# One transformer layer on one core: the positions of the attention pipeline's items changed, and the head loop's back jump given a hint

**Profile.** The page is one execution under the profiler, slowest core; times in us unless marked ns, Lnnn a source line. Parts: engine busy times, 40 slices in busy tenths (PEclk is TensorE's granted clock), DMA queues, the critical chain, the costliest instruction groups (busy, mean ns, idle before and its releaser), DMA issues.

```text
span 2009.7 us, 33304 instructions
## 1 busy us (share of the span) xinstructions
PE 1901.3 (95%) x9090; PEld 1532.9 (76%) x9090; DVE 1575.7 (78%) x2831; ACT 1232.8 (61%) x2381; POOL 988.1 (49%) x907
## 2 busy tenths in 40 slices
PE   7999999999999999999999999999996699999998
PEld 5777777777777777777777777777774488888886
DVE  4888888788878878888888888888888566655553
ACT  4777777677767767777777777777776321122221
POOL 1556565656656655665665656565655332211110
PEclk9999999999999999999999999999997799999999
DMA  4011111112111101111111101111114455501100
GB/s 126 22 38 48 27 43 27 45 27 53 27 44 27 48 29 49 25 46 34 38 46 24 50 22 48 27 43 32 33 27 126 126 183 194 188 27 43 42 21 22
DMA packets 103035, 107.91 MB, mean 54 GB/s; under 512 B 16560, under 2 KB 73904, under 8 KB 100784
## 3 DMA queue, kind: packets, MB, share of 16 engines
q1 hardware_dynamic: 99824, 100.59, 17.5%
q0 software_dynamic: 1280, 4.20, 0.5%
q10 hardware_dynamic: 1728, 0.79, 0.2%
HBM read 80.25 MB, written 25.30 MB: 53 GB/s over the span
## 4 chain that ended last, share of the span: by engine, by line
PE 78%; DVE 8%; issue 6%; ACT 4%; DMA 2%; DVEq 0%; ACTq 0%; POOL 0%; SPq 0%; POOLq 0%
PE bank L777 8%; PE bank L779 7%; PE bank L778 7%; PE bank L843 6%; PE bank L808 6%; PE bank L809 5%; PE bank L810 5%; PE bank L845 5%; PE bank L844 5%; PE bank L1408 3%; PE bank L1409 3%; PE bank L1148 3%; PE bank L1149 3%; PE bank L1150 3%; PE bank L1392 2%
## 5 line engine op out<-in xcount | busy, mean ns | idle before, releaser
L521 POOL TENSOR_TENSOR lo_odd<-p_odd,p_hi 128x512 fp32r<-128x512 f32 (+1 forms) x352 | 394.4, 1132 | 338.4 <-ACT p_hi L537 147.1
L521 POOL TENSOR_TENSOR lo_even<-p_even,p_hi 128x512 fp32r<-128x512 f32 (+3 forms) x288 | 325.7, 1142 | 268.9 <-ACT p_hi L537 113.1
L688 DVE TENSOR_TENSOR top<-bank,top 128x512 f32<-128x512 f32 (+2 forms) x528 | 311.5, 590 | 126.1 <-ACT p_odd L537 71.2
L777 PE MATMUL bank<-x_hi,w_hi 128*128 128x512 f32 x768 | 321.8, 419 | 40.3 <-issue 14.6
L537 ACT ACTIVATE p_hi<-p_odd 128x512 fp32r<-128x512 f32 (+1 forms) x352 | 199.6, 567 | 187.0 <-PE bank L845 181.3
L779 PE MATMUL bank<-x_hi,w_lo 128*128 128x512 f32 x768 | 303.4, 395 | 0.0
L778 PE MATMUL bank<-x_lo,w_hi 128*128 128x512 f32 x768 | 302.7, 394 | 0.0
L843 PE MATMUL bank<-p_hi,v_hi 128*128 128x512 f32 (+3 forms) x640 | 253.8, 397 | 9.7 <-ACT z_raw L537 6.9
L537 ACT ACTIVATE p_hi<-p_even 128x512 fp32r<-128x512 f32 (+3 forms) x288 | 164.3, 571 | 142.8 <-PE bank L845 139.8
L808 PE MATMUL bank<-q_hi,k_hi 128*128 128x512 f32 (+3 forms) x640 | 236.5, 370 | 0.0
L845 PE MATMUL bank<-p_hi,v_lo 128*128 128x512 f32 (+3 forms) x640 | 235.7, 368 | 0.0
(11 more groups left out here) (122 smaller groups left out, 3991.0 us busy)
## 6 DMA issues: line engine op xcount, KB each, us to landing
rinv_all<-rinv_scratch SPq DMA_DIRECT2D x64, 256.0 KB, 3.7
z_scratch<-z_raw SPq DMA_DIRECT2D x64, 256.0 KB, 2.4
zt_raw<-z_scratch SPq DMA_DIRECT2D x16, 1024.0 KB, 4.8
x_raw<-in_xT SPq DMA_DIRECT2D x4, 1024.0 KB, 6.7
f_raw<-in_w SPq DMA_DIRECT2D x16, 256.0 KB, 3.8
f_raw<-in_w2T SPq DMA_DIRECT2D x16, 256.0 KB, 2.6
wo_raw<-in_wo SPq DMA_DIRECT2D x8, 512.0 KB, 3.4
x_t<-in_x SPq DMA_DIRECT2D x16, 256.0 KB, 4.9
```

The source lines that it names most:

```text
L521: pool.tensor_tensor(slot(s, n, True)[:, 0:w], slot(s, n)[:, 0:w], p_hi[:, n % PRING, 0:w].bitcast(F32), ALU.subtract).then_inc(lo_done, 1)
L777: nc.tensor.matmul(out[:], w_hi[:, col, c, :], x_hi[:, c, blk], start=(c == 0), stop=False)
```

**Starting point.**

| | before |
|---|---|
| median of three runs | 2011.52 us (2007.27 to 2011.81) |
| profiled execution | 2011.39 us, span 2009.7 us |
| TensorE matmul (PE) busy | 1901.3 us, 95% of the span |
| VectorE (DVE) busy | 1575.7 us, 78% |
| ScalarE (ACT) busy | 1232.8 us, 61% |
| GpSimd (POOL) busy | 988.1 us, 49% |
| mean granted clock of TensorE | 0.982 |
| chain that ended last | PE 78%, DVE 8%, issue 6%, ACT 4%, DMA 2% |

**Computes.**

```python
# x: 1 x 2048 x 512; W_Q, W_K, W_V: 16 x 512 x 128; W_O: 16 x 128 x 512; w1: 2048 x 512; w2: 512 x 2048
def _L0_attn_ref(x, W_Q, W_K, W_V, W_O, b_Q, b_K, b_V, b_O):
    q = jnp.einsum('bpd,hde->bphe', x, W_Q) + b_Q
    k = jnp.einsum('bpd,hde->bphe', x, W_K) + b_K
    v = jnp.einsum('bpd,hde->bphe', x, W_V) + b_V
    scores = jnp.einsum('bqhe,bkhe->bhqk', q, k) / ATTN_SCALE
    scores = jnp.where(causal, scores, IGNORE)
    attn = jax.nn.softmax(scores, axis=-1)
    z = jnp.einsum('bkhe,bhqk->bqhe', v, attn)
    return jnp.einsum('bqhe,hed->bqd', z, W_O) + b_O

def _L0_ffn_ref(x, w1, b1, w2, b2):
    h = jnp.einsum('bsd,fd->bsf', x, absmean_quant(w1)) + b1     # weights become -1, 0 or 1
    return jnp.einsum('bsf,df->bsd', jax.nn.gelu(h, approximate=False), absmean_quant(w2)) + b2

x = _layernorm(x + _L0_attn_ref(x, ...))
x = _layernorm(x + _L0_ffn_ref(x, ...))
```

**Change tried.** Positions move: scores begin at 9.75 instead of 9.0, the subtraction leads its product with the values by 4.25 tiles instead of 5.0, and all distances between an item and its producer come from one table, `AFTER`. `copy` follows `s` by 1.45 tiles instead of 0.4. A short unit on a ring bank may lie between 1.5 and 2.45 tiles into a projection unit of 3.33 tiles instead of 1.2 to 2.9, `tmax` is put 2.2 tiles behind the last scores instead of 1.2, and `diag` 1.9 tiles ahead of `shift` instead of 0.7. The number and the shape of the instructions that compute stay as they are. The head loop is made by `nc.Fori` with the engine named and `hint_back_edge=True`, instead of `eng.Fori`.

```diff
--- before.py
+++ after.py
@@ -40,7 +40,12 @@
 PRING = 4
 UNITS = ("q0", "k0", "q1", "k1", "q2", "k2", "q3", "v0", "v1", "k3", "v2", "v3")
 STEP = NT / len(UNITS)
-S_AT, LAG, LEAD = 9.0, 25.0, 5.0
+S_AT, LAG, LEAD = 9.75, 25.0, 4.25
+
+
+AFTER = dict(
+    copy=1.45, exp=1.2, hi=2.05, sum=1.2, lo=2.25, total=0.45, tsum=0.8, rinv=0.9, z=0.5, norm=1.2,
+    early=0.05, diag=1.9, tmax=2.2, top=0.55, after=0, vx=0, v=0.75, w0=1.5, w1=2.45, sep=0.2)
 
 
 def width(i):
@@ -81,16 +86,16 @@
     at, taken = {}, []
     for n, u in enumerate(UNITS):
         at[("unit", n)] = (n * STEP, n % 2)
-    small = {("vx", int(u[1])): (n + 1) * STEP + 1.2 for n, u in enumerate(UNITS) if u[0] == "v"}
-    small.update({("tmax", g): S_AT + ENDS[g] - 1 + 1.2 for g in range(GROUPS)})
+    small = {("vx", int(u[1])): (n + 1) * STEP + AFTER["vx"] for n, u in enumerate(UNITS) if u[0] == "v"}
+    small.update({("tmax", g): S_AT + ENDS[g] - 1 + AFTER["tmax"] for g in range(GROUPS)})
     for key, pos in sorted(small.items(), key=lambda x: x[1]):
         while True:
             n, rest = int(pos // STEP), pos - int(pos // STEP) * STEP
-            if rest < 1.2:
-                pos = n * STEP + 1.2
-            elif rest > 2.9:
-                pos = (n + 1) * STEP + 1.2
-            if all(abs((pos - t + NT / 2) % NT - NT / 2) >= 0.5 for t in taken):
+            if rest < AFTER["w0"]:
+                pos = n * STEP + AFTER["w0"]
+            elif rest > AFTER["w1"]:
+                pos = (n + 1) * STEP + AFTER["w0"]
+            if all(abs((pos - t + NT / 2) % NT - NT / 2) >= AFTER["sep"] for t in taken):
                 break
             pos += 0.2
         taken.append(pos)
@@ -118,33 +123,34 @@
         put((n + 1) * STEP, "unit", n)
         if u[0] == "v":
             put(at[("vx", int(u[1]))][0], "vx", int(u[1]))
-            put(at[("vx", int(u[1]))][0] + 0.3, "v", int(u[1]))
+            put(at[("vx", int(u[1]))][0] + AFTER["v"], "v", int(u[1]))
     for i, (g, kt) in enumerate(TILES_IN):
         pos = S_AT + i
         put(pos, "s", i)
-        put(pos + 0.4, "copy", i)
-        put(pos + LAG - LEAD, "sub", i)
-        put(pos + LAG - LEAD + 0.9, "exp", i)
-        put(pos + LAG - LEAD + 1.3, "hi", i)
-        put(pos + LAG - LEAD + 2.25, "lo", i)
+        put(pos + AFTER["copy"], "copy", i)
+        post = pos + LAG - LEAD
+        put(post, "sub", i)
+        put(post + AFTER["exp"], "exp", i)
+        put(post + AFTER["hi"], "hi", i)
+        put(post + AFTER["lo"], "lo", i)
         put(pos + LAG, "pv", i)
     for g in range(GROUPS):
         for eng, js in sum_plan(g):
-            put(S_AT + first_tile(g) + js[-1] + LAG - LEAD + 1.2, "sum", g, eng, js)
+            put(S_AT + first_tile(g) + js[-1] + LAG - LEAD + AFTER["sum"], "sum", g, eng, js)
         last = S_AT + ENDS[g] - 1
         top = at[("tmax", g)][0]
         put(top, "tmax", g)
-        put(top + 0.1, "top", g)
-        use = max(top + 1.0, S_AT + first_tile(g) + LAG - LEAD - 0.5)
-        put(use - 0.7, "diag", g)
+        put(top + AFTER["top"], "top", g)
+        use = max(top + AFTER["after"], S_AT + first_tile(g) + LAG - LEAD - AFTER["early"])
+        put(use - AFTER["diag"], "diag", g)
         put(use, "shift", g)
-        end = last + LAG - LEAD + 1.2
-        put(end + 0.1, "total", g)
-        put(end + 0.5, "tsum", g)
-        put(end + 0.9, "rinv", g)
-        put(end + (0.9 if g else 2.5), "spread", g)
-        put(last + LAG + 0.2, "z", g)
-        put(max(last + LAG, end + 0.9) + 2.5, "norm", g)
+        end = last + LAG - LEAD + AFTER["sum"]
+        put(end + AFTER["total"], "total", g)
+        put(end + AFTER["tsum"], "tsum", g)
+        put(end + AFTER["rinv"], "rinv", g)
+        put(end + (0 if g else 1.6) + AFTER["rinv"], "spread", g)
+        put(last + LAG + AFTER["z"], "z", g)
+        put(max(last + LAG, end + 0.9) + AFTER["norm"], "norm", g)
     for n, pos in enumerate((26.0, 36.0, 43.0)):
         put(pos, "split", n)
     for n, pos in enumerate((5.0, 8.0, 10.0)):
@@ -387,7 +393,7 @@
 
         run(Head(None, 0), first_frame())
         run(Head(None, 1), frame(False, False))
-        with eng.Fori(Head.LEAST, H - 2, 2) as h:
+        with nc.Fori(Head.LEAST, H - 2, 2, engines=(eng.engine,), hint_back_edge=True) as h:
             run(Head(h, 0), frame(False, False))
             run(Head(h, 1), frame(False, False))
         run(Head(None, H - 2), frame(False, False))
```

**Estimate beforehand.** The prediction took TensorE to set the head loop's pace, so only its waits counted. From 2011.5 us it took off 20 for the jumps and 15 for the order, added 2 for depth: 1978 us, between 1960 and 1995.

**Outcome.** Change in run time: -4.1%.

| | before | after |
|---|---|---|
| median | 2011.32 us | 1927.21 us (1926.8 to 1929.19, 4 runs) |
| ratio | | 0.9588, 95% interval 0.9571 to 0.9605 |
| span of the profiled execution | 2009.7 us | 1925.4 us |
| PE / DVE / ACT busy | 95 / 78 / 61% | 97 / 82 / 63% |
| chain: PE, DVE, issue, ACT | 78, 8, 6, 4% | 91, 4, 2, 1% |

The account below looks back on a forecast made before the run.

Parts of the forecast that it names:

- The jump: Head loop's back edge: five jumps cost TensorE 23 us in all; announced, each still costs half a microsecond; 20 us gained.
- The order: Short units in the head loop: TensorE's waits for row-maximum and subtractions, 23 us over 16 heads, 15 counted as gained.
- The totals' wait stays: TensorE's wait of 3.3 us for the totals remains, as their copy leads the transposes by 0.35 tiles, not 0.4.
- The deeper pipeline: The pipeline gets 0.75 tiles deeper, at 2.3 us a tile, which costs 2 us back at the end.
- The other side: Later copies make full ScalarE and VectorE release three score banks late: 40 us lost against 20, 2031 us; slower given 0.05.

**Why the prediction was wrong in size and right in direction.**

The main cause: in the order before, ScalarE came too early to items that wait for TensorE. `hi` stood 0.3 tiles behind the product that frees its buffer, the copy 0.4 tiles behind its scores, and `hi` waited 242.8 us in 1100. Each stop held up the items behind it that were ready: VectorE stood 89 us in 1100 at its running maxima for late copies (2 us after the change), its subtractions, diagonals and totals came late with them, and TensorE waited for these at its short units. The new order puts `hi` 1.8 and the copy 1.45 tiles behind TensorE and spaces the short units more widely; it alone, without the hint, brings 2010.4 to 1931.8 us. Three runs show the parts. `hi` moved later by itself, beside the hint, brought 1991.4 down to 1959.7 us. The changed kernel with the copy put back by itself, and with it VectorE's maximum, which has the same position, took 1996.2 us instead of 1927.2. With the spacing of the short units put back it took 1967.0. The way from ScalarE over VectorE to TensorE is read from the waits in the traces; no run moved VectorE's items alone.

- **The jump: 20 us forecast, by itself right.** The forecast took the pause of 3 us at each jump, and the slow matmuls behind it, as saved but for half a microsecond. The hint alone, with all positions as before, gave 19 us (1991.4 us): the heads with a jump went from about 97.9 to 93.6 us. TensorE shows no pause at the announced jumps, where the forecast had assumed half a microsecond; the head behind the loop's end took 1 us more instead. But the gain doesn't add: beside the new order the hint is worth 4.6 us (1931.8 to 1927.2), since there an unannounced jump leaves TensorE idle for only 0.7 to 1.1 us, not 2.1 to 3.5, and the granted clock stays at 1.00. The sum counted the two parts as separate. (The forecast also had the clock fall in the pause; the trace has it at 1.00 through the pause and at 0.50 only behind it.)
- **The order: 15 us forecast, 79 measured alone. This is the step that failed.** It failed twice. First in size: the forecast took 19 us in 1200 (the wait for the maximum's reduction 10.2, for the subtractions ahead of the shift 8.8) as all that TensorE lost there. That is the idle time between matmul records, which last 0.39 us while starts are 0.23 apart, so that up to 0.16 us of each stall is hidden. By start times these steps lost about 37 us in 1100, and by the length of a head, which fell from 93.5 to 89.6 us, it was 46 in 1100 and 62 over 16 heads; five heads with a jump, which had taken 4.4 us more and now take 1.2 more, make up 16. Then in mechanism: it looked for the gain in the distances of the short units alone and gave the moves of `hi` and the copy none, only a risk. But `hi` alone brought 32 us, and without the copy's move 69 us of the gain are lost.
- **"The totals' wait stays": wrong.** The forecast judged by positions, since the total's copy leads the transposes that read it by 0.35 tiles instead of 0.4. The total was late because VectorE was; after the change TensorE doesn't wait for it inside the loop. With only the copies put back the wait for the total became the largest: 45.1 us in 1100 on the weight loads.
- **The deeper pipeline, 2 us back at the end: about nothing.** The first shift comes 1.3 us later, the part behind the last one is 3.3 us shorter.
- **The other side, copies a tile later holding up the three score banks (2031 us): the opposite.** The forecast took ScalarE as full, but it was busy 76 us of 100. TensorE waited 0.6 us for a score bank in 1100 us after the change; it is the early copies that cost 69 us.
- **What the forecast didn't see: the parts need each other.** In the changed kernel the spacing of the short units saves 40 us (1967.0 without it). With the tiles' items at their old positions, most of the new spacing took 2002.5 us with the copy of a group's result kept early and 2055.8 with it late, both worse than the old spacing there (1991.4). Part of that loss is that one transposition of the maxima stayed right ahead of the unit that needs its bank: TensorE's weight loads waited 20.4 us in 1100 for it, 8 more than with the old spacing. So it isn't shown that the whole new spacing would lose there.

Left open: of the 2.0 us by which an unannounced jump's pause is shorter in the new order, 0.9 us is that the sequencer comes to the branch with 2.96 us of matmuls still ahead of it and not 2.05; why the branch itself takes 1.1 us less isn't shown. Nor were the lead, the start of the scores and the exponential's place tried one by one.

**What to carry to other kernels.**

In a pipeline of in-order engines, put an item that waits for the pacing engine well behind what it waits for (here more than a tile of 2.3 us): a stop there delays the ready items behind it, and the bill shows up on the pacing engine at quite another, short unit. An engine with time to spare has to wait somewhere; choose a place with nothing urgent behind it. Size TensorE's stalls by the distance of matmul starts or by the length of a whole period, here a head, not by the idle time between matmul records. Don't add up the gains of two changes that fill the same pauses: here 19 and 79 us alone gave 84 together. And try the parts of a reordering together: beside the hint, the tiles' positions without the spacing gave 24 of the 64 us that both gave, and most of the spacing without the tiles' positions lost 11.

**What the runs showed of the hardware.**

TensorE's granted clock was 1.00 while it stood still at each of the five jumps before (2.1 to 3.5 us), fell to 0.50, the lower of its two levels (1.2 and 2.4 GHz), within a microsecond of the first matmul after it, and stayed there for 3.4 to 3.5 us. Behind the first jump matmuls started 0.43 us apart then; the row of that stretch has, from left to right, the busy time of TensorE's matmuls and weight loads, VectorE, ScalarE and GpSimd, the granted clock, and the DMA engines' share and rate:

```profile
364.60:367.80 3.20, 3.20 (x10) 2.42 (x8) 0.00 (x0) 0.95 (x3) 1.73 (x2) 0.50 0.30 84
```

After the pauses of 0.7 to 1.1 us at the same place in the new order without the hint it stayed at 1.00.

A taken branch of the loop kept TensorE's sequencer for 3.9 to 5.3 us before, for 3.4 to 3.8 us in the new order, and for 0.3 to 0.5 us with the hint; the one that leaves the loop took 0.08 to 0.09 us in all of them. The hint left no pause at the jumps on TensorE. With it, the head behind the loop's end took 1.0 us more (the hint alone) or 1.5 us more (the changed kernel) than the others; without it, it didn't. The packets of one instruction queue (q14 on the page) went from 121 without the hint (before, and with the order alone) to 89 with the hint alone and 90 with both.

The Trainium skill says in "Runtime: NRT & Kernel Launch", section "Instruction fetch mechanics", that a taken branch to a target outside the two pages that an engine holds makes it wait for the fetch of the target's page. The branches of 3.4 to 5.3 us, and of 0.08 us where the branch isn't taken, agree; that these waits are such a fetch, no run shows by itself.
